# A GpSimd gather loop of four batches instead of one, with two chunk products and one set of diagonals moved in the engines' orders

**Trace summary.** How to read it: one execution, slowest core, us unless ns; L and a number is a source line. 1 busy time by engine, 2 the same in 40 slices (tenths; PEclk the granted TensorE clock), 3 DMA queues, 4 the chain that set the end, 5 groups by cost and what they waited for, 6 DMA issues and landing times.

```text
span 9479.9 us, 195566 instructions
## 1 busy us (share of the span) xinstructions
PE 8121.4 (86%) x50335; PEld 7137.7 (75%) x50335; DVE 7273.3 (77%) x30090; ACT 6114.9 (65%) x18725; POOL 6809.7 (72%) x7198
## 2 busy tenths in 40 slices
PE   6678888888888888888888888888888888888888
PEld 4577777777777777777777777777777777777777
DVE  2478778778778778778778778778778778778776
ACT  3356666666666666666666666666666666666665
POOL 0577777777777777777777777777777777777776
PEclk7689999999999999999999999999999999999999
DMA  2266667666666666666666667666666666667666
GB/s 64 81 196 224 227 215 232 223 219 226 230 214 229 227 220 222 225 216 229 224 219 227 223 219 230 228 214 229 225 219 228 224 217 228 225 218 230 225 219 206
DMA packets 668602, 2036.55 MB, mean 215 GB/s; under 512 B 150128, under 2 KB 177136, under 8 KB 667376
## 3 DMA queue, kind: packets, MB, share of 16 engines
q1 hardware_dynamic: 317968, 1074.93, 32.7%
q0 software_dynamic: 344832, 942.08, 32.4%
q10 hardware_dynamic: 4576, 5.44, 0.2%
HBM read 2017.66 MB, written 4.19 MB: 213 GB/s over the span
## 4 chain that ended last, share of the span: by engine, by line
DVE 32%; POOL 26%; issue 17%; PE 11%; ACT 8%; DMA 5%; ACTq 0%; DVEq 0%; POOLq 0%
POOL G L420 26%; DVE x_all L1172 8%; DMA G<-in_key_value_rows,idx 5%; DVE bank L1148 4%; PE bank L910 3%; ACT x_all L609 2%; DVE rowf L1302 2%; DVE hot L1297 2%; DVE hot L1290 2%; DVE spare L1185 2%; ACT diag L545 2%; PE bank L788 1%; PE bank L792 1%; DVE S L1181 1%; DVE S L1191 1%
## 5 line engine op out<-in xcount | busy, mean ns | idle before, releaser
L420 POOL DMA_INDIRECT G<-in_key_value_rows,idx x7184 | 6807.8, 948 | 2637.3 <-issue 2432.2
L910 PE MATMUL bank<-x_all 128*128 128x256 f32 x16128 | 3840.5, 386 | 74.7 <-ACT x_all L617 67.1
L910 PEld LDWEIGHTS bank<-x_all 128*128 128x128 f32 x16128 | 2993.4, 193 | 502.5 <-issue 142.8
L609 ACT ACTIVATE x_all<-x_all,e 128x128 f32<-128x128 f32 x8064 | 2542.9, 391 | 1052.6 <-DVE x_all L1172 1049.6
L1172 DVE SCALAR_TENSOR_TENSOR x_all<-counts,thr,bank 128x128 f32<-128x128 f32 x8064 | 2192.5, 340 | 153.5 <-ACT x_all L617 138.4
L617 ACT ACTIVATE x_all<-bank 128x512 f32<-128x512 f32 x2016 | 1180.4, 589 | 576.3 <-PE bank L896 404.8
L788 PE MATMUL bank<-diag,G 128*128 128x128 f32 x7168 | 1484.1, 291 | 18.3 <-ACT diag L545 8.7
L792 PE MATMUL bank<-G,diag 128*128 128x128 f32 x7168 | 1463.0, 288 | 0.0
L1148 DVE SCALAR_TENSOR_TENSOR bank<-G,w,bank 128x256 f32<-128x256 f32 x2925 | 1227.0, 482 | 259.6 <-DMA G<-in_key_value_rows,idx 232.3
L896 PE MATMUL bank<-ident,x_all 128*128 128x128 f32 x8064 | 1249.6, 284 | 199.8 <-ACT x_all L609 164.0
L896 PEld LDWEIGHTS bank<-ident,x_all 128*128 128x128 f32 x8064 | 981.7, 146 | 357.9 <-issue 216.8
(11 more groups left out here) (155 smaller groups left out, 8281.1 us busy)
## 6 DMA issues: line engine op xcount, KB each, us to landing
x_all<-in_dense_rows SPq DMA_DIRECT2D x2016, 512.0 KB
G<-in_key_value_rows,idx POOLq DMA_INDIRECT x7184
G<-in_adj SPq DMA_DIRECT2D x32, 256.0 KB, 2.9
x_t<-in_x SPq DMA_DIRECT2D x64, 64.0 KB
out_x<-y SPq DMA_DIRECT2D x64, 64.0 KB, 3.5
keys_bd<-in_pk_keys_t ACTq DMA_DIRECT2D x4, 128.0 KB, 2.9
wqpk_sb<-in_L_ffn_Wq_pk ACTq DMA_DIRECT2D x1, 512.0 KB, 4.4
wq_sb<-in_L_ffn_Wq ACTq DMA_DIRECT2D x1, 512.0 KB, 5.1
```

Of the source, the lines that this page charges most:

```text
L420: pool.indirect_dma_start(G[:, slot * ROWS + s, :], None, kv, bass.IndirectOffsetOnAxis(idx[:, c, col:col + 1], 0)).then_inc(landed[slot], 16)
L609: last = nc.scalar.activation(masked[:, g % W_RING, i, :], masked[:, g % W_RING, i, :], ACT.Copy, scale=e1[:, c, b:b + 1])
L910: last = nc.tensor.matmul(dense_ps, maskedT[:, g % 2, i, :], t_ring[:, g % T_RING, i, :], start=(g == 0 and i == 0), stop=(g == NGROUPS - ...
```

**Timings so far.**

| | us |
|---|---|
| median of 3 runs | 9515.72 (9508.24 to 9522.21) |
| profiled execution | 9482.58, span 9479.9 |
| TensorE matmuls busy | 8121.4 (86%) |
| VectorE busy | 7273.3 (77%) |
| GpSimd busy | 6809.7 (72%) |
| ScalarE busy | 6114.9 (65%) |

**Reference program.**

```python
# x: 32 batches x 256 positions x 128; 8 heads; 16 table rows per head and position
q = (layernorm(x) @ Wq).reshape(b, n, 8, 128) * 128 ** (-0.5)
kv_scores, ind = _pk(layernorm(x), Wq_pk, pk_keys)   # top 16 of 128x128 key pairs per head, softmax weights
k = einsum('bnhk,bnhkd->bnhd', kv_scores, keys_table[ind])
v = einsum('bnhk,bnhkd->bnhd', kv_scores, values_table[ind])
sim = where(causal, einsum('bihd,bjhd->bhij', q, k), lowest)
out = einsum('bhij,bjhd->bhid', softmax(sim), v)
x = x + out.reshape(b, n, 8 * 128) @ Wo
```

**Patch.** GpSimd's loop body holds four batches (896 gathers) and runs 8 times instead of 32. In TensorE's list for c = 0, k0.3 moves from behind q0 to ahead of l; in its list for c = 1, k1.2 moves from behind g9 to ahead of g8. In ScalarE's list for c = 0, D0.3 moves from behind n to ahead of it. VectorE's lists keep their order.

```diff
 PE_STEPS = (
-    "... k0.1 M2 g4 k0.2 M3 M4 l g5 q0 k0.3 q1 s0 q2 M5 g6 g7 ..."
+    "... k0.1 M2 g4 k0.2 M3 M4 k0.3 l g5 q0 q1 s0 q2 M5 g6 g7 ..."
...
-    "... q0 q1 g7 M5 M6 g8 f0 M7 a0 g9 k1.2 k1.3 q2 f1 ..."
+    "... q0 q1 g7 M5 M6 k1.2 g8 f0 M7 a0 g9 k1.3 q2 f1 ..."
...
 ACT_STEPS = (
-    "... e2 D0.2 u- c4 e3 c5 e4 n D0.3 D2.0 c6 l e5 ..."
+    "... e2 D0.2 u- c4 e3 c5 e4 D0.3 n D2.0 c6 l e5 ..."
...
-            with pool.Fori(0, B) as n:
-                for c in range(C):
-                    gather(n, c)
+            with pool.Fori(0, B // 4) as i:
+                for k in range(4):
+                    for c in range(C):
+                        gather(i * 4 + k, c)
```

**Outcome.** The kernel now needs 0.81% more time.

The changed kernel took 9591.89 us (median of 4 runs, 9587.37 to 9595.48); the kernel before, on the same chip, 9512.32 us (4 runs). The ratio is 1.0081, 95% interval 1.0069 to 1.0093: about 80 us slower, outside the range that was given. The profiled execution took 9588.65 us, its span is 9586.1 us.

What follows compares the result with a forecast made beforehand. The prediction took GpSimd to bound this stretch. From 9515.7 us it took about 55 us, stalls removed and a little from the loop less 5 us returning at the cast, giving 9460 us, range 9425 to 9500.

Steps and rivals of the forecast that it cites:

- GpSimd bounds the stretch at 1.25 us a gather: On GpSimd: 0.94 us busy plus 0.31 us ordinary idle per gather, 280 us for a batch's 224; only further stalls can go.
- The stalls at the gathers that wait for k0.3 and k1.2: GpSimd's waits on TensorE: 75 us of real stall, carried by two places; 45 to 65 us expected to go.
- Both chunks' rows had landed over 30 us earlier: Gathered rows for k0.3 and k1.2 on TensorE: said to be there over 30 us earlier, by the gathers' own spacing.
- f0 behind k1.2 comes another 1 us later: Strongest way to a loss: l, q0, q1, row numbers and f0 late, GpSimd losing at the cast; about 9540 us, slower 0.06.
- VectorE follows GpSimd: At the row-number cast: part of the gain returns as longer waiting, but VectorE itself waits for gathers; 5 us taken off.
- The longer loop gives 0 to 10 us: At GpSimd's loop top: the cast releases the gather, not the branch; 0 to 10 us for 24 vanished loop ends.
- k0.3 ahead of the layer norm's transposition falls into idle time: On TensorE ahead of l: k0.3 fills idle time, of which 204.5 us in 63 pieces wait for l's input.
- D0.3 ahead of the deviation costs nothing that is not paid back: On ScalarE ahead of n: layer norm maybe about 1 us later, paid back by k0.3 leaving that path.

**Why the prediction was wrong.**

The main cause: in its new place the chunk product k1.2 had to wait on TensorE for its diagonals. The change moved the product ahead on TensorE but left ScalarE's step that writes them (D1.2) behind an exponential with its table load and an evacuation. TensorE idled 4.4 us there in each batch. Behind it the transposition g8 of head 7's path began 68.7 instead of 61.9 us after the tile's first gather, and the key scores f0 69.4 instead of 64.3 us. VectorE, which had not waited there, stood 4.1 us in its step m12 until g8's result was out of its bank, and the row numbers behind that step, by which GpSimd gathers, came 3.8 us later (all means of 27 batches of the traces). With this move alone in the kernel before the time was 9596.1 us, ratio 1.0094; with it undone in the changed kernel 9486.76 us, ratio 0.9984; with it kept and only D1.2 moved ahead 9431.41 us, ratio 0.9928.

Point by point:

- *GpSimd bounds the stretch at 1.25 us a gather, and only stalls beyond the ordinary 0.30 us can go or come.* Right in the main. The gathers' busy time moved by 12 us of 6808; the stalls of a batch went from 4.47 to 7.33 us, and to 2.95 with D1.2 moved ahead as well. But the first gather of a batch waits for VectorE's row numbers in every trace, 1.48 to 2.21 us beyond the ordinary, so these last stalls are not GpSimd's own. Busy shares do not show this engine as the limit (72% before, against 77% on VectorE), because the 0.30 us ahead of each of 7184 gathers count as idle. The Trainium skill ("Perfetto Trace Analysis", Identifying the Most-Contended Engine) goes by the highest occupancy; by that rule VectorE would have come ahead of GpSimd here, and the trace does not bear it out: of the 284.7 us of a batch before the change, 280 are gathers at their ordinary spacing.
- *The stalls at the gathers that wait for k0.3 and k1.2 hold most of 75 us, and 45 to 65 will go.* These two stalls went, and more of them than forecast: 0.73 and 1.56 us a batch became 0.00 and 0.01, which is 71 us in 31 batches. Others came in their place. With k1.2 fed in time, GpSimd's waits on TensorE fell to 59.4 us over 170, that is nearly all of the excess, and the kernel ended at 9431 us. That is below the 9460 that were forecast, but it is no test of that sum, since it also holds what the move of D1.2 gives by itself.
- *Both chunks' rows had landed over 30 us earlier, so the products can go ahead.* This is the step that failed. It checked one of the two things that a product waits for, the gathered rows, and not the other, the diagonals. For k0.3 the change moved the diagonals too; for k1.2 it did not. TensorE then waited 4.4 us for them in each batch. ScalarE's list and its timeline of the kernel before showed it: D1.2 began at 5106.67, 2.2 us behind the start of g8 (5104.47), ahead of which k1.2 was to stand.
- *f0 behind k1.2 comes another 1 us later, as the way to the other side.* The direction was seen, with 6% for it, but the term was far too small: f0 came 5.0 us later on average, since k1.2 waited 4.4 us ahead of it and then took 3.3 us, less the 2.7 us that TensorE had idled ahead of g8 and f0 before. The time that was given for this way, about 9540 us, does not follow from its terms either: it adds 80 us, and two terms of 1 us in 31 pairs make 62.
- *VectorE follows GpSimd, so what comes back at the row numbers is 5 us.* It holds only while VectorE's other inputs keep their time. Here g8 and f0 were late by TensorE's own wait, and GpSimd waited 2.5 us in each batch for the row numbers of heads 4 and 5.
- *The longer loop gives 0 to 10 us, since the row numbers and not the branch release the first gather.* Right: the loop alone gave ratio 0.9999 (0.9989 to 1.0008), and a branch shows as 0.06 us.
- *k0.3 ahead of the layer norm's transposition falls into idle time, and D0.3 ahead of the deviation costs nothing that is not paid back.* Right as far as tried: with these two and the loop, without the move of k1.2, the kernel took 9486.76 us, ratio 0.9984. What each of the two does alone is open.

**What to carry to other kernels.**

Before a step moves forward in an in-order engine's list, look up the time at which each of its inputs is ready, those from a lightly loaded engine as well: here ScalarE, 64% busy, held the diagonals back, and everything behind the step waited with it. A producer has to move with its consumer; putting four ScalarE instructions ahead turned 1.0081 into 0.9928. A stall that is taken away where it shows says nothing of the steps that now stand behind the moved one: follow those that feed the limiting engine, also by way of a third one. Here VectorE's wait showed at g8's result, in a step for head 7 that stands ahead of the row numbers in its list.

**What the runs showed of the hardware that was not expected.**

In the changed kernel TensorE's wait for the diagonals D1.2 is followed by a stretch at a lower clock. The windows of its trace over the wait and what follows (us, busy of PE, PEld, DVE, ACT, POOL with counts, granted TensorE clock, DMA share, GB/s):

```profile
5159.40:5162.80 3.40, 0.09 (x2) 0.06 (x1) 1.78 (x8) 3.22 (x8) 2.48 (x4) 1.00 0.92 312
5162.80:5165.40 2.60, 2.60 (x17) 2.60 (x18) 0.47 (x2) 0.00 (x0) 1.99 (x3) 0.69 0.65 232
5165.40:5167.60 2.20, 2.20 (x10) 1.97 (x10) 0.48 (x2) 0.99 (x2) 1.59 (x3) 0.59 0.31 99
```

While TensorE idles the granted clock is still full (2.4 GHz); in the chunk product k1.2 behind the wait and in g8 and f0 it averages 0.69 and 0.59, that is mostly the lower level of 1.2 GHz. The pairs of the chunk's matmuls went from 0.39 to 0.63 us while it ran:

```profile
5163.52 0.39 PE L793 MATMUL bank<-G,diag 128*128 128x128 f32 x2
...
5164.54 0.63 PE L789 MATMUL bank<-diag,G 128*128 128x128 f32 x2
```

k1.2 as a whole takes 3.28 us on average where it took 1.95 before the change. In the kernel before, f0 and the product behind it ran at the lower level in the same tile, behind shorter idle times ahead of g8 and f0 (2.47 and 1.71 us); here in the same columns:

```profile
5107.00:5110.00 3.00, 3.00 (x7) 2.42 (x8) 2.86 (x13) 2.41 (x7) 2.18 (x3) 0.50 0.39 127
```

So, as far as these rows show, the change moved the slow stretch onto the chunk rather than made it: the mean granted clock of the execution is 0.937 on both sides. With the diagonals written earlier, so that k1.2 fills the first of these idle times, it is 0.946.

From the end of a VectorE cast to the gather that waits for it there pass 0.97 us, and 1.03 with a loop's branch between them; neither varied by more than 0.01 us in the 31 batches.
